# A four-engine pipelined hybrid block: the current token's exponent argument formed on VectorE, with a new order of the tick for all stages

**Trace summary.** The page is one execution under the profiler, slowest core; times in us unless marked ns, Lnnn a source line. Parts: engine busy times, 40 slices in busy tenths (PEclk is TensorE's granted clock), DMA queues, the critical chain, the costliest instruction groups (busy, mean ns, idle before and its releaser), DMA issues.

```text
span 1519.3 us, 23667 instructions
## 1 busy us (share of the span) xinstructions
PE 1323.7 (87%) x7245; PEld 934.6 (62%) x7245; DVE 1323.4 (87%) x2185; ACT 1265.6 (83%) x2461; POOL 1313.5 (86%) x1459
## 2 busy tenths in 40 slices
PE   1578888989898988989898798989999999989997
PEld 0235566656565666656565575667676778857676
DVE  5999898989899898999898988977999856689995
ACT  4679889898989898898899889887787788978874
POOL 6899999999999999999999989998998833468884
PEclk9769999999999999999999999999999999999999
DMA  7000000000000000000000000000000000000001
GB/s 213 0 1 1 1 1 1 2 0 30 1 1 2 1 2 0 2 1 1 1 1 1 1 1 1 8 22 29 22 22 1 1 1 1 1 1 22 29 28 36
DMA packets 26926, 18.56 MB, mean 12 GB/s; under 512 B 1073, under 2 KB 26161, under 8 KB 26801
## 3 DMA queue, kind: packets, MB, share of 16 engines
q1 hardware_dynamic: 26800, 17.05, 3.8%
HBM read 12.85 MB, written 4.19 MB: 11 GB/s over the span
## 4 chain that ended last, share of the span: by engine, by line
POOL 51%; PE 18%; issue 18%; DVE 8%; ACT 4%; SPq 1%; DMA 0%; POOLq 0%; DVEq 0%; ACTq 0%
POOL ln_rs L586 9%; POOL er L624 9%; POOL rv L636 5%; POOL dh L618 4%; POOL dh L649 4%; POOL ln_rs L584 3%; POOL ln_rs L583 3%; POOL ln_rs L588 3%; PE ps L1166 2%; POOL W L689 2%; PE ps L1198 2%; PE ps L1216 2%; POOL er L630 2%; PE ps L1107 2%; PE ps L1145 1%
## 5 line engine op out<-in xcount | busy, mean ns | idle before, releaser
L1090 PE MATMUL ps<-xk,W 128*128 128x512 f32 x512 | 264.6, 600 | 0.0
L1107 PEld LDWEIGHTS ps<-W,kf 128*128 128x128 f32 x2048 | 245.2, 193 | 30.7 <-issue 29.9
L1107 PE MATMUL ps<-W,kf 128*128 128x128 f32 x2048 | 250.6, 276 | 0.0
L734 ACT ACTIVATE z<-X,ln_rs 128x128 f32<-128x128 f32 x512 | 210.7, 487 | 32.6 <-POOL ln_rs L588 32.6
L1077 PE MATMUL ps<-W,rc 128*128 128x128 f32 x512 | 78.1, 299 | 105.1 <-DVE rc L368 105.0
L1077 PEld LDWEIGHTS ps<-W,rc 128*128 128x128 f32 x512 | 67.3, 205 | 154.5 <-issue 152.2
L586 POOL TENSOR_TENSOR ln_rs<-ln_rs,mhalf 128x4 f32<-128x4 f32 x128 | 158.9, 1241 | 0.0
L1007 PEld LDWEIGHTS ps<-idn,z 128*128 128x128 f32 x664 | 82.0, 142 | 121.0 <-issue 116.6
L624 POOL TENSOR_SCALAR er<-d,vec 128x512 f32<-128x512 f32 x64 | 149.2, 2332 | 6.4
L835 ACT ACTIVATE kf<-ps 128x512 f32<-128x512 f32 x256 | 148.6, 581 | 3.2 <-PE ps L1090 2.9
L1007 PE MATMUL ps<-idn,z 128*128 128x128 f32 x664 | 101.7, 276 | 40.8 <-ACT z L734 36.7
(11 more groups left out here) (167 smaller groups left out, 4027.7 us busy)
## 6 DMA issues: line engine op xcount, KB each, us to landing
X<-x_in SPq DMA_DIRECT2D x16, 256.0 KB, 6.7
xi<-x_in SPq DMA_DIRECT2D x16, 256.0 KB, 2.9
out<-X SPq DMA_DIRECT2D x16, 256.0 KB, 2.3
W<-weights SPq DMA_DIRECT2D x4, 832.0 KB, 8.4
W<-fp4w SPq DMA_DIRECT2D x1, 560.0 KB, 3.7
row<-rows SPq DMA_DIRECT2D x1, 192.0 KB, 2.9
wqkv<-qkv SPq DMA_DIRECT2D x1, 96.0 KB, 5.9
idn<-ident SPq DMA_DIRECT2D x1, 64.0 KB, 3.1
```

The source lines that it names most:

```text
L734: last = e.activation(chunk(dst, j), chunk(src, j), ACT.Identity, bias=rs[:, 1, j:j + 1], scale=rs[:, 0, j:j + 1])
L1090: e.matmul((pF0, pF1)[f % 2][:, :], w_of(r, WCK + f), xk[r % 2][:, :], start=True, stop=True).then_inc(kf_mm[f], 1)
L1107: last = e.matmul(chunk(pKV, j), kf[r % 3][:, f, j * 128:(j + 1) * 128], w_of(r, WCV + f), start=f == 0 and j == 0, stop=f == 3, skip_grou ...
```

**Old kernel.**

| quantity | before |
|---|---|
| median of 3 runs (lowest to highest) | 1520.29 us (1517.81 to 1522.3) |
| the profiled execution's own time | 1520.85 us |
| its span | 1519.3 us |
| TensorE matmul busy | 1323.7 us, 87% |
| VectorE busy | 1323.4 us, 87% |
| ScalarE busy | 1265.6 us, 83% |
| GpSimd busy | 1313.5 us, 86% |
| chain that ended last | GpSimd 51%, TensorE 18%, issue 18%, VectorE 8%, ScalarE 4% |

**Reference program.**

```python
for l in range(4):
    h = layernorm(x, ln1_w[l], ln1_b[l]); hh = time_shift(h)
    xk, xv, xr = [h * tm[l] + hh * (1 - tm[l]) for tm in (tmk, tmv, tmr)]
    k, v, sr = xk @ Wk[l].T, xv @ Wv[l].T, sigmoid(xr @ Wr[l].T)
    # wkv, for each token, w = -exp(time_decay), u = time_first
        qq = max(pp, u + kk)
        out = (exp(pp - qq) * aa + exp(u + kk - qq) * vv) / (exp(pp - qq) * bb + exp(u + kk - qq))
        qq2 = max(pp + w, kk)
        aa, bb, pp = exp(pp + w - qq2) * aa + exp(kk - qq2) * vv, exp(pp + w - qq2) * bb + exp(kk - qq2), qq2
    x = x + (sr * out) @ Wo[l].T
    h = layernorm(x, ln2_w[l], ln2_b[l]); hh = time_shift(h)
    x = x + sigmoid(mix(h, hh, cmr) @ Wcr[l].T) * (square(relu(mix(h, hh, cmk) @ Wck[l].T)) @ Wcv[l].T)
x = x0 + x                      # x0: the input
x = x + fp4_ffn(layernorm(x)); x = x + causal_attention(layernorm(x)); x = x + fp4_ffn(layernorm(x))
```

**Patch.**

`arg_r` moves from GpSimd to VectorE with the same operation, operands and waits. Each engine's list of stages is put into another order, and many offsets change: an RWKV job now runs from `bn1` at offset 1 to `add_xb` at offset 13, and the feed-forward jobs begin at tick `NR + 3`, so that there are 133 ticks in place of 137. No other stage is added, removed or altered. In the ScalarE and TensorE lists below, the feed-forward and attention stages are cut.

```diff
--- before.py
+++ after.py
@@ -28,8 +28,8 @@
 Q_G, Q_U, Q_D, NQ = 0, 384, 768, 1120
 KC = [(0, 128), (128, 128), (256, 96)]
 
-Q_AT = 49
-FFN_AT = NR + 7
+Q_AT = 55
+FFN_AT = NR + 3
 ATT_AT, FFN2_AT, TICKS = FFN_AT + NB, FFN_AT + 2 * NB, FFN_AT + 3 * NB + 18
 
 
@@ -314,6 +314,12 @@
                     w.wait_ge(pp_done, r + 1)
                     e.tensor_tensor(dd[r % 2][:, :], pK[:, :], pp[r % 2][:, 0:T], ALU.subtract).then_inc(d_done, 1)
 
+            def arg_r(r):
+                if 0 <= r < NR:
+                    w.wait_ge(y_done, r - 1)
+                    w.wait_ge(d_done, r + 1)
+                    e.tensor_scalar(er[r % 2][:, :], dd[r % 2][:, :], v_of(r, TF), CAP, ALU.add, ALU.min).then_inc(argr_done, 1)
+
             def mul_rv(r):
                 if 0 <= r < NR:
                     w.wait_ge(er_done, r + 1)
@@ -511,57 +517,58 @@
 
             prepare_vectors()
             for t in range(TICKS):
-                weights_scales(t - Q_AT)
+                fh_max(ffn_job(t - 7))
+                fh_add(ffn_job(t - 8), 1)
+                fh_scale(ffn_job(t - 7))
+                fh_sub(ffn_job(t - 8), 1)
+                mul_up(ffn_job(t - 6), 0)
+                fh_inverse(ffn_job(t - 7))
+                fx_max(ffn_job(t - 3))
+                mul_up(ffn_job(t - 6), 1)
+                weights_rounded(t - Q_AT - 5)
+                bn2(t - 8)
+                f_bn(ffn_job(t - 1))
                 a_add(att_job(t - 8))
-                mix_k(t - 13)
+                mix_r(t - 11)
                 a_mask(att_job(t - 6), 0)
-                mul_up(ffn_job(t - 6), 1)
+                init_stats(t)
+                mul_up(ffn_job(t - 6), 2)
+                mix_rt(t - 4)
+                a_bn(att_job(t))
                 a_max(att_job(t - 6), 0)
                 fx_add(ffn_job(t - 4))
-                weights_rounded(t - Q_AT - 14)
+                fx_scale(ffn_job(t - 3))
+                a_mask(att_job(t - 6), 1)
+                fx_sub(ffn_job(t - 4))
+                a_max(att_job(t - 6), 1)
+                mul_y(t - 7)
+                mix_t(t - 4)
+                arg_r(t - 5)
+                a_mask(att_job(t - 6), 2)
+                a_max(att_job(t - 6), 2)
+                mix_k(t - 10)
+                init_affine(t - 1)
+                scan_bb(t - 6)
+                gated(t - 6)
+                weights_scales(t - Q_AT)
+                mul_u(t - 7)
+                mul_rv(t - 5)
+                rwkv(t - 7)
+                gate(t - 12)
+                mul_s1(t - 5)
+                mul_up(ffn_job(t - 6), 3)
+                bn1(t - 1)
+                a_mask(att_job(t - 6), 3)
+                scan_aa(t - 5)
+                a_max(att_job(t - 6), 3)
+                fh_add(ffn_job(t - 7), 0)
+                a_inverse(att_job(t - 7))
                 fx_inverse(ffn_job(t - 3))
-                init_affine(t - 4)
-                fx_sub(ffn_job(t - 4))
-                mul_y(t - 10)
-                mul_up(ffn_job(t - 6), 2)
-                a_mask(att_job(t - 6), 1)
-                gated(t - 10)
-                a_inverse(att_job(t - 7))
-                scan_bb(t - 9)
-                mul_rv(t - 9)
-                a_max(att_job(t - 6), 1)
-                bn2(t - 11)
-                a_mask(att_job(t - 6), 2)
-                gate(t - 15)
-                init_stats(t)
-                mul_u(t - 10)
-                mul_s1(t - 9)
-                a_max(att_job(t - 6), 2)
-                rwkv(t - 10)
-                a_bn(att_job(t))
-                mix_t(t - 7)
-                fx_max(ffn_job(t - 2))
-                fh_add(ffn_job(t - 7), 0)
-                mix_rt(t - 8)
-                scan_aa(t - 9)
-                a_mask(att_job(t - 6), 3)
-                mul_up(ffn_job(t - 6), 3)
-                bn1(t - 5)
-                a_max(att_job(t - 6), 3)
+                scan_pp(t - 4)
+                add_xa(t - 7)
+                prepare(t - 2)
+                sub_d(t - 4)
                 fh_sub(ffn_job(t - 7), 0)
-                f_bn(ffn_job(t))
-                scan_pp(t - 7)
-                add_xa(t - 10)
-                fh_max(ffn_job(t - 6))
-                prepare(t - 1)
-                sub_d(t - 7)
-                fx_scale(ffn_job(t - 2))
-                mix_r(t - 13)
-                fh_scale(ffn_job(t - 6))
-                mul_up(ffn_job(t - 5), 0)
-                fh_inverse(ffn_job(t - 6))
-                fh_add(ffn_job(t - 7), 1)
-                fh_sub(ffn_job(t - 7), 1)
 
         def gpsimd():
             e = nc.gpsimd
@@ -617,12 +624,6 @@
                     w.wait_ge(h1_done, r + 1)
                     e.tensor_tensor(dh1[r % 2][:, :], h1[r % 2][:, 1:T + 1], h1[r % 2][:, 0:T], ALU.subtract).then_inc(dh1_done, 1)
 
-            def arg_r(r):
-                if 0 <= r < NR:
-                    w.wait_ge(y_done, r - 1)
-                    w.wait_ge(d_done, r + 1)
-                    e.tensor_scalar(er[r % 2][:, :], dd[r % 2][:, :], v_of(r, TF), CAP, ALU.add, ALU.min).then_inc(argr_done, 1)
-
             def add_den(r):
                 if 0 <= r < NR:
                     w.wait_ge(rv_done, r + 1)
@@ -700,28 +701,27 @@
 
             constants()
             for t in range(TICKS):
+                add_xb(t - 13)
+                add_num(t - 6)
+                fh_scaled(ffn_job(t - 8), 0)
+                fx_divided(ffn_job(t - 4))
+                rs1(t - 2)
+                weights_scaled(t - Q_AT - 13)
+                rs2(t - 8)
+                init_rsqrt(t)
+                fh_scaled(ffn_job(t - 8), 1)
+                fh_divided(ffn_job(t - 7), 0)
+                add_den(t - 6)
+                add_res(ffn_job(t))
+                add_bias(att_job(t - 3))
+                fh_divided(ffn_job(t - 7), 1)
+                fx_scaled(ffn_job(t - 4))
+                sub_dh(t - 9)
+                weights_divided(t - Q_AT)
+                sub_dh1(t - 3)
+                scaled_p(t - 6)
                 f_rsqrt(ffn_job(t - 1))
-                fh_scaled(ffn_job(t - 8), 0)
-                fh_divided(ffn_job(t - 7), 0)
-                init_rsqrt(t - 2)
-                rs1(t - 6)
-                fh_scaled(ffn_job(t - 8), 1)
-                scaled_p(t - 10)
-                weights_divided(t - Q_AT - 6)
-                add_res(ffn_job(t))
-                sub_dh1(t - 7)
-                add_den(t - 9)
-                add_bias(att_job(t - 7))
-                fx_scaled(ffn_job(t - 4))
-                arg_r(t - 8)
-                weights_scaled(t - Q_AT - 14)
-                fh_divided(ffn_job(t - 7), 1)
-                add_xb(t - 15)
-                fx_divided(ffn_job(t - 3))
-                sub_dh(t - 12)
-                add_num(t - 9)
                 a_rsqrt(att_job(t - 1))
-                rs2(t - 11)
 
         def scalar():
             e = nc.scalar
@@ -952,51 +952,51 @@
 
             prepare_vectors()
             for t in range(TICKS):
...
+                norm2(t - 9)
...
+                square(t - 12, 1)
+                init_z(t - 1)
                 f_z(ffn_job(t - 2))
...
                 keep_x(ffn_job(t - 9))
                 fx_magic(ffn_job(t - 4))
+                args(t - 5)
                 keep_pt(att_job(t - 7), 0)
...
+                relu(t - 11, 0)
...
+                relu(t - 11, 1)
                 keep_pt(att_job(t - 7), 1)
...
-                tanh_r(t - 9)
...
-                square(t - 14, 0)
-                keep_h1(t - 7)
-                square_1(t - 10)
-                norm2(t - 12)
-                relu(t - 13, 0)
...
+                square_1(t - 7)
+                keep_h2(t - 9)
+                exp_r(t - 5)
...
+                exp_d(t - 5)
+                tanh_c(t - 11)
+                keep_h1(t - 3)
                 keep_pt(att_job(t - 7), 2)
-                square(t - 14, 1)
...
-                relu(t - 13, 1)
                 a_exp(att_job(t - 6), 1)
...
+                seeds(t - 6)
...
                 keep_pt(att_job(t - 7), 3)
-                keep_h2(t - 12)
...
-                tanh_c(t - 14)
...
-                args(t - 8)
...
                 keep_ag(att_job(t - 5))
-                norm1(t - 6)
...
-                exp_r(t - 8)
...
+                relu(t - 11, 2)
+                square(t - 11, 0)
+                relu(t - 11, 3)
...
+                norm1(t - 2)
                 silu(ffn_job(t - 5), 0)
-                relu(t - 13, 2)
...
-                seeds(t - 9)
-                init_z(t - 2)
-                exp_d(t - 8)
                 put_x(ffn_job(t - 8))
                 keep_hq(ffn_job(t - 8), 2)
...
+                tanh_r(t - 4)
                 fh_magic(ffn_job(t - 7), 1)
...
-                relu(t - 13, 3)
 
         def tensor():
             e = nc.tensor
@@ -1218,51 +1218,51 @@
                     last.then_inc(pv_mm, 1)
 
             for t in range(TICKS):
...
+                ff_keys(t - 11, 0)
...
+                ff_values(t - 12, 0)
...
```

(169 more changed lines are left out.)

**Predicted.** The prediction took VectorE's list, 14.0 us, to bound an RWKV tick, 14.2 us with waits; 1520 - 43 (RWKV ticks) - 10 (four ticks saved) = 1467 us, 8 times in 10 between 1442 and 1500 us.

**Effect.** The kernel now needs 4.0% less time.

The kernel after took 1459.92 us (1458.0 to 1460.59), the kernel before 1520.45 us in the same comparison: a ratio of 0.9601 with a 95% interval of 0.9584 to 0.9618. It is 60.5 us faster.

What follows compares the result with a forecast made beforehand.

Steps and rivals of the forecast that it cites:

- GpSimd was the limit before: RWKV part: GpSimd's nearly gapless list sets the 14.87 us tick; without the moved stage's 2.41 us it needs 12.46 us.
- VectorE becomes the limit, at 14.0 us of list: RWKV tick after the change: VectorE's own list of 13.51 us plus 0.5 us allowed for the moved stage.
- 0.2 us a tick for waits between four engines: RWKV part: in-order lists leave waits and operations stretch, so a tick takes 14.2 us, not 14.0; 43 us saved.
- Four ticks saved, 10 us: Filling of the pipeline, where jobs are few: the four ticks saved lie there and give an estimated 10 us.
- The feed-forward and attention part, nothing: Feed-forward and attention part: it does the same work, so no gain or loss was counted there.
- The sum: Whole kernel: 1520 us less 43 us for RWKV ticks and 10 us for saved ticks, 1467 us.
- The way to the other side: RWKV ticks: waits of about 1.5 us along a same-tick chain make 15.3 us, about 1540 us; slower had chance 0.08.
- 13 offsets in place of 15: RWKV jobs: they pass in fewer offsets, so argument, exponential, both products and scan stand in one tick.

**Why the prediction was right, and where its steps missed.**

**The main cause of the outcome.** Moving the argument to VectorE and the new order work only together, as far as the places tried for it show. In the even RWKV stretch a tick fell from 14.87 to 13.80 us: VectorE's wait of 1.36 us for a product of GpSimd went, the argument added 0.40 us, and the time for which VectorE's operations are held by GpSimd's stayed at 0.7 us. To be held means here that an operation lasts longer, with no wait shown, while the other engine's operations run. With the move alone, in the old order, three operations of VectorE were held for 1.98 us a tick, ticks took 14.64 to 15.19 us and the kernel 1531.52 us, slower than the 1520.45 us before; with the order alone a tick stayed at 14.87 us and the kernel took 1540.05 us in its one run; with both it took 1459.92 us. What the order does is to keep most of VectorE's operations that read two SBUF tiles, and the moved one, away from GpSimd's row of 128x512 operations, beside which they are held. Taken by themselves, 16 mixes (VectorE operations that read two SBUF tiles) and 8 GpSimd adds took 18.80 us together and 10.69 and 9.79 us apart, while with one input in PSUM the pair took 10.62 us. In the kernel, putting just two mixes back beside GpSimd's large operations lengthened each by 0.8 us, the tick to 14.85 us and the kernel to 1522.82 us. This agrees with the Trainium skill, "GPSIMD Engine Reference", section "Key points", which says that GpSimd shares its SBUF interfaces with VectorE and contends with VectorE instructions that have two SBUF inputs or run in a two-port mode.

**GpSimd was the limit before: right, but not by its own work alone.** The forecast took its nearly gapless list, 14.87 us, and subtracted the stage's 2.41 us to get 12.46 us. Part of that list was time for which small operations were held: a 128x4 product that takes 0.20 us once in a tick took 0.76 us the other time. After the change it takes 1.67 us there, and GpSimd still shows 193 of 200 us busy. A list without gaps on this engine was no proof of 14.87 us of work.

**VectorE becomes the limit, at 14.0 us of list: right in kind, too high in size.** The list was put at 13.51 us without its wait, and 0.5 us was allowed for the moved stage. The stage took 0.40 us from start to start, and VectorE is busy in every microsecond of the stretch. But the 13.51 us contained 0.70 us of held mixes (1.17, 0.89 and 0.86 us for 0.74 us each). Without them the list is 12.81 us, with the new stage 13.21 us; after the change it measures 13.12 us, and one mix is held 0.68 us on top. Doubling the moved stage, 0.40 us more, lengthened the tick by only 0.13 us, since that mix was then held 0.26 us less. So the forecast of 14.0 us came out 0.2 us too high, by the moved stage (0.40 us for 0.5) and by 0.1 us elsewhere in the list, while the held time within it, which the forecast didn't know of, stayed the same. The limit is VectorE's list together with GpSimd's row of large operations, not either list.

**0.2 us a tick for waits between four engines: missed.** The forecast took 14.2 us, 43 us saved. The trace shows no wait of VectorE in 400 us, and a tick of 13.80 us: in the RWKV part this made about 62 us. That VectorE's operations stretch beside others was seen, as one more reason to expect less; that the order decides how much they stretch was not.

**Four ticks saved, 10 us: too small for what lies ahead of the feed-forward part.** Three of them lie ahead of the first difference `k - pp`, which comes 7.1 us earlier. The fourth is a full RWKV tick, 14.87 us before; together 22 us. But the last RWKV jobs now reach two ticks further into the feed-forward part, and 11 us come back there. No run changed the number of ticks by itself; these are readings of the two traces. (From the first `k - pp` to the first addition of the input 77.1 us were saved; less that tick, 62 us.)

**The feed-forward and attention part, nothing: the step that failed most.** It grew by 11.6 us to the last attention result and by 12.3 us from there to the end. In the last block two tiny tensor_scalars of VectorE were held in the new order, 946 ns for 289 and 569 ns for 262, and a tick took 11.01 us in place of 10.11 us. With that block alone put back into the old order the kernel took 1451.54 us, 8.4 us less. The 11.6 us have another place: 11.0 of them lie in the first nine ticks of the part, where the last RWKV jobs still run: the last addition of an RWKV job starts 99.6 us behind the first one of this part, in place of 76.1 us. Behind these ticks both kernels take 10.5 us a tick in the first block. So the forecast's "same work" was wrong, as the RWKV jobs reach two ticks further into this part; how much of the 11.0 us comes from that and how much from the new order stays open.

**The sum.** Forecast -43 - 10 + 0 = -53 us, measured -60.5 us: about -62 - 22 + 24. The misses partly cancelled: that the total came within 8 us of 1467 us is in part luck, and the range of 1442 to 1500 us was wide enough.

**The way to the other side** was a slower kernel at about 1540 us, by waits along argument, exponential, products and scan in one tick. In the kernel after VectorE doesn't wait for them at all. With the order alone, where GpSimd forms the argument in 2.78 us, it does wait, 0.87 us a tick; that kernel did take 1540.05 us, but with ticks of 14.87 us and 26 us more in the feed-forward and attention part. The "13 offsets in place of 15" hold for a job of the first layer, from its loading on; from its first normalisation to its last addition an RWKV job takes 12 ticks after the change and took 10 before.

**What to carry to other kernels.**

Before moving an operation between GpSimd and VectorE, compare each operation's duration with the shortest one of its form in the trace: where no wait explains it, the difference is holding, and it moves with the order. As far as these runs show, put VectorE's operations with two SBUF inputs, and its SBUF tensor_scalars, beside GpSimd's small operations, and those that read PSUM beside GpSimd's large ones. Where several parts of a program share one order, look at each part: an order that suits one can cost in another, and here the last block wanted its own.

**What the runs showed of the hardware.**

- Holding works both ways and shows as longer duration, not as idle time: mixes rose from 0.74 to a mean of 1.25 us beside GpSimd's adds, the adds from 1.22 to 1.62 us each (9.79 and 12.94 us for 8).
- GpSimd's 128x4 operations are held by VectorE's mixes but don't hold them: 8 pows took 10.22 us in place of 7.87 beside 16 mixes, which took their usual 10.69 us.
- How much is held depends on GpSimd's operation: beside 8 of its tensor_scalars of 128x512 (15.94 us alone) 16 mixes took 12.09 us, and the tensor_scalars 19.53 us, so that the two ran in part side by side.
- A two-step tensor_scalar of 128x512 took GpSimd 1.99 us each (15.94 us for 8), longer than its add of two tiles (9.79 us for 8), and VectorE 0.40 us (6.43 us for 16), against 0.67 us for the mix. The Trainium skill, "VectorE: DVE Perf Modes", section "Mode 2×_2P — use both read ports for one tensor", has an f32 tensor_scalar from SBUF to SBUF use both read ports for its one tensor and give two results a cycle; its short time, and that adds hold it (14.57 in place of 6.43 us), agree.
